# Expert steps placed later within the steps of an interleaved attention and expert loop

### What is the reference?

```python
xn = _layernorm(x)
# attention: 16 heads, 128 + 64 features each, causal
attn = einsum('bhqd,bhkd->bhqk', q_full, k_full) * scale
attn_weights = softmax(where(causal, attn, -inf))
out = einsum('bhqk,bhkd->bhqd', attn_weights, v) @ w_o
# experts: 64, the best 8 of each token, at most 64 tokens for each expert
gate = einsum('ech,ehf->ecf', xb, w_gate)
up = einsum('ech,ehf->ecf', xb, w_up)
yb = einsum('ecf,efh->ech', silu(gate) * up, w_down)
x = x + attention(xn) + experts(xn)
```

### What was edited?

Within a step, the expert part moves behind the scores. In odd steps TensorE runs scores, values, expert products and transposes of probabilities; in even steps scores, transposes of probabilities and expert transposes. ScalarE and VectorE follow that order. ScalarE copies the high half of an output in the step of its values, not at the start of the next one. GpSimd fetches the rows of the next experts one step later.

```diff
@@ GpSimd
-                if g % 4 == 0 and 0 < p < PAIRS - 1:
+                if g % 4 == 1 and 0 < p < PAIRS - 1:
                     fetch((p + 1) % 4, p + 1)
@@ ScalarE
             for g in range(UNITS):
-                if g % 2 == 0 and g > 0:
-                    o_high(g // 2 - 1)
-                experts(g)
                 if g + 2 < UNITS:
                     exps(g + 2)
+                if g % 2 == 1:
+                    o_high(g // 2)
+                    experts(g)
                 if g + 1 < UNITS:
                     pt_out(g + 1)
-            o_high(UNITS // 2 - 1)
+                if g % 2 == 0:
+                    experts(g)
```

### Where does the old version spend its time?

One profiled execution on the slowest core, in us unless ns is written; L12 is line 12 of the kernel. 1 busy time (PEld: TensorE's weight loads), 2 busy tenths in 40 slices (PEclk: granted clock), 3 DMA queues, 4 the chain that ended last, 5 costly groups with the idle time before them and its releaser, 6 DMA issues.

```text
span 590.4 us, 12483 instructions
## 1 busy us (share of the span) xinstructions
PE 544.1 (92%) x4010; PEld 353.5 (60%) x4010; DVE 417.6 (71%) x1114; ACT 337.7 (57%) x1059; POOL 325.8 (55%) x461
## 2 busy tenths in 40 slices
PE   2979988999899699999999999989999899998995
PEld 2645554555455466566655667556676566766885
DVE  5657745989899686777777777777877777774111
ACT  2765643656667665766656666566666666764000
POOL 0033014988789735666654666546675464764553
PEclk9995557999999999999999999999999999999999
DMA  8995643000000232343432434333343333421764
GB/s 273 210 377 181 115 84 105 2 2 1 0 0 1 14 92 61 83 103 81 101 81 62 104 79 107 77 84 86 75 108 75 98 74 73 105 38 19 226 212 134
DMA packets 76009, 56.11 MB, mean 95 GB/s; under 512 B 28592, under 2 KB 74544, under 8 KB 75696
## 3 DMA queue, kind: packets, MB, share of 16 engines
q1 hardware_dynamic: 68816, 45.51, 27.6%
q0 software_dynamic: 6144, 9.44, 9.3%
q10 hardware_dynamic: 992, 0.43, 0.3%
HBM read 38.86 MB, written 13.34 MB: 88 GB/s over the span
## 4 chain that ended last, share of the span: by engine, by line
PE 49%; DVE 7%; issue 5%; POOL 5%; ACT 1%; DMA 1%; POOLq 0%; SPq 0%; DVEq 0%
PE psum L1166 13%; PE psum L1155 13%; PE psum L1134 5%; PE psum L1136 4%; PE psum L1135 4%; PE psum L1186 4%; DVE small L923 3%; POOL work L507 2%; PE psum L1196 2%; POOL work L509 2%; PE psum L1138 1%; PE psum L1179 1%; DVE work L940 1%; DVE queries L857 1%; DMA first_by_slot<-first_tokens 1%
## 5 line engine op out<-in xcount | busy, mean ns | idle before, releaser
L459 POOL TENSOR_SCALAR work<-work,small 128x32 f32<-128x32 f32 (+15 forms) x224 | 112.5, 515 | 127.5 <-DVE small L929 127.4
L648 ACT ACTIVATE work<-psum,small 128x512 f32<-128x512 f32 (+3 forms) x256 | 133.0, 533 | 3.8 <-DVE small L923 3.0
L656 ACT ACTIVATE work<-psum 128x512 f32<-128x512 f32 (+3 forms) x128 | 57.0, 445 | 109.9 <-PE psum L1155 109.7
L1155 PE MATMUL psum<-constants,work 128*128 128x128 f32 x640 | 97.0, 282 | 0.6 <-DVE work L940 0.3
L923 DVE TENSOR_REDUCE small<-psum 128x2 f32<-128x832 f32 (+15 forms) x128 | 92.0, 718 | 6.9 <-PE psum L1138 6.3
L1166 PE MATMUL psum<-work,values 128*64 128x256 f32 x640 | 83.2, 389 | 9.0 <-DVE work L940 8.9
L1155 PEld LDWEIGHTS psum<-constants,work 128*128 128x128 f32 x640 | 68.0, 141 | 29.3 <-issue 19.4
L1102 PE MATMUL psum<-work 128*128 128x512 f16 x320 | 81.9, 390 | 3.4 <-issue 3.4
L940 DVE COPY work<-psum 128x512 f32<-128x512 f32 (+3 forms) x128 | 61.7, 482 | 22.4 <-PE psum L1155 21.2
L1134 PE MATMUL psum<-keys_t,queries 128*128 128x448 f16 (+15 forms) x256 | 70.6, 281 | 1.7 <-DVE queries L857 1.4
L1136 PE MATMUL psum<-keys_t,queries 128*128 128x448 f16 (+15 forms) x256 | 69.9, 279 | 0.0
(11 more groups left out here) (140 smaller groups left out, 946.0 us busy)
## 6 DMA issues: line engine op xcount, KB each, us to landing
work<-in_L_ffn_w_gate_dram SPq DMA_DIRECT2D x32, 192.0 KB, 2.5
work<-in_L_ffn_w_up_dram SPq DMA_DIRECT2D x32, 192.0 KB, 2.7
work<-in_L_ffn_w_down_dram SPq DMA_DIRECT2D x32, 192.0 KB, 3.1
moe_sums<-queries SPq DMA_DIRECT2D x1, 4224.0 KB, 16.8
work<-moe_sums SPq DMA_DIRECT2D x32, 128.0 KB, 2.3
queries<-in_L_attn_h_dram SPq DMA_DIRECT2D x4, 512.0 KB, 8.7
queries<-in_L_attn_w_o_dram SPq DMA_DIRECT2D x1, 2048.0 KB, 29.1
token_rows<-work SPq DMA_DIRECT2D x1, 2048.0 KB, 21.6
```

Source lines behind the costliest of these rows:

```text
L459: pool.tensor_scalar(x, x, rinv[:, g % 4, s:s + 1], 1.0, ALU.mult, ALU.mult).then_inc(s_nrm[s], 1)
L648: ins = act.activation(PR[g % 4][:, s, 0:n], bank[:, 2 * (g % 2) + s, 0:n], ACT.Exp, bias=nmax[:, g % 4, s:s + 1], accum_out=sums[:, g % 4 ...
L656: act.activation(PT[:, c, 1, 0:n], bank[:, 5, 0:n], ACT.Copy).then_inc(s_pte[1], 1)
L1155: ins = pe.transpose(bank[:, 4 + s, k * P:(k + 1) * P], PR[g % 4][:, s, k * P:(k + 1) * P], ident)
```

### How long did it take before?

| what | value |
|---|---|
| median of 3 runs | 592.4 us (590.66 to 595.14) |
| the profiled execution | 592.17 us, span 590.4 us |
| TensorE (PE) busy | 544.1 us, 92% of the span |
| VectorE (DVE) busy | 417.6 us, 71% |
| ScalarE (ACT) busy | 337.7 us, 57% |
| GpSimd (POOL) busy | 325.8 us, 55% |

### Did it help?

New time over old: 1.0615, so slower.

The kernel after the change takes 627.01 us (626.79 to 634.92, 4 runs) against 592.5 us (590.66 to 595.14, 4 runs): a ratio of 1.0615 with a 95% interval of 1.0569 to 1.0662. By the two medians it is 34.5 us slower, a ratio of 1.058; three of the four runs after the change lie within 0.4 us of each other.

What follows compares the result with a forecast made beforehand. The matmul engine (TensorE) was taken to set the pace; 1.2 us more per long and short pair, about 0.9 us over 32 pairs, made 28 us in all, giving 620 us, between 603 and 636.

Steps and rivals of the forecast that it cites:

- the copy end 2.2 us after the gate products: Every second odd step: VectorE's copy of the next transposes, behind the gate chain, ends about 2.2 us after the gate products.
- TensorE's wait at the transposes: After about 1.7 us of transposes and large scores, TensorE waits some 0.5 us for VectorE's copy to free the bank.
- the row maximum start 0.9 us late: The row maximum following the copy on VectorE slips by 0.5 us and by the leftover subtraction, some 0.9 us in all.
- the remaining 0.4: The leftover subtraction on VectorE, which with the 0.5 us wait makes the row maximum some 0.9 us late.
- From the row maximum to the short values: From the row maximum's start to the values takes 1.99 us, of which TensorE already idles 0.83 us.
- the chain (379.84 to 381.71): VectorE's gate chain, with ScalarE's exponential, takes 1.87 us; before the change it runs under the long value products.
- The sum: 1.2 us more per pair of long and short query tiles, less for medium: about 0.9 us over 32 pairs, 28 us.
- The lost filling: The wait ahead of the values grows because down products no longer fill it; no separate size given.
- The counterforce: Earlier high-half copy mostly removes VectorE's 30.8 us wait; if the 8.5 us value waits vanish too, 584 us; chance of faster 0.07.

### Why was the prediction right, and what its sum left out?

**The main cause.** The loss of 34.5 us comes from the gate and up products being put behind the long values. VectorE takes its operations in the order of its program, and its chain for the gate stands there ahead of its copy of the transposed probabilities. Once the products come late, VectorE stands idle for the exponential and then runs the chain (398.14 to 399.94), and TensorE's next transposes wait for the bank (28.4 us in all, 0.3 before). With the gate products alone moved ahead of the values, VectorE's order untouched, the kernel took 596.65 us: the ratio to the kernel before fell from 1.0615 to 1.0055. With the chain cut from four operations to one, the kernel after took 595.71 us, 31.3 us less; the same cut in the kernel before was worth 2.5 us. VectorE's standing at the head of the chain, 43.0 us in all, is not the price by itself: it was still 43.0 us with the short chain. The price is the length of a chain that starts late and has the copy behind it.

The Trainium skill, "TensorE: Matmul & The Clock Gate", section "Architectural detail: the array is 16× 32×32, not 1× 128×128", says that ScalarE and VectorE are strict first-in, first-out queues. The trace agrees: VectorE's copy began at 399.86, after the chain, while ScalarE had copied the other bank of the same transposes at 398.21.

**The mechanism, step by step.** For a long tile the prediction had the copy end 2.2 us after the gate products; in the trace it was 2.33 us (397.81 to 400.14). TensorE's wait at the transposes was put at 0.5 us and was 0.83 (399.45 to 400.28). It had the row maximum start 0.9 us late; the scores ended at 399.45 and it began at 400.39, 0.94 us later (0.04 us in the kernel before). That this came out so close is in part luck: the copy ended 0.69 us after the scores, not 0.5, and the subtraction behind it put the row maximum off by 0.25 us more, not by the remaining 0.4. From the row maximum to the short values it had 1.99 us; it was 1.97 (400.39 to 402.36). One reading was off, and nothing in the sum hangs on it: before the change the chain (379.84 to 381.71) lies mostly under the large scores, as the long values begin only at 381.10.

```profile
381.10 1.95 PE L1166 MATMUL psum<-work,values 128*64 128x256 f32 x16
```

**The sum.** The prediction took 1.2 us for each pair of a long and a short tile and 0.9 us as the average of 32 pairs. The chain of waits shows the starts of two long values in a row, in the kernel before and in the one after:

```profile
381.17 1.88 PE psum L1166 x16
...
392.14 1.88 PE psum L1166 x16
```

```profile
395.28 1.88 PE psum L1170 x16
...
407.44 1.88 PE psum L1170 x16
```

The period grew from 10.97 to 12.16 us, by 1.19. So the long pairs were sized right. Over 32 pairs the measured loss is 34.5 / 32 = 1.08 us each, so the sum of 28 us was 6.5 us short. The larger part of that was no term of the sum: in three pairs TensorE's clock fell (below), and from long values to long values they took 1.3, 1.5 and 1.4 us more than the same tiles of the last sequence at the full clock, 4.2 us in all. Without them the loss is some 30.3 us, or 0.95 us for each pair, so the average of 0.9 us was nearly right. The measured 627.0 us lies within the range of 603 to 636 us, 7 us above the 620 us forecast.

**The lost filling.** The prediction let the wait ahead of the short values grow because the down products no longer fill it, without a price of its own; beside the 0.9 us of the late row maximum, its 1.2 us for a long pair leave 0.3. With the gate products put back ahead of the values and the down products left where the change had put them, that wait is 1.16 us (0.83 before, 1.20 after the change), and the long values of two tiles follow each other after 11.26 us (381.48 to 392.74), 0.29 more than before. In the whole kernel 3.0 us of loss remained, and the value products' waits came to 13.1 us against 8.5 before. So lost filling costs about 0.3 us in a long pair at most, and some 3.0 us in all, where the chain runs early; what it costs while the chain is late was not measured alone.

**The counterforce.** The prediction's way to a faster end was VectorE's 30.8 us of waiting for the high half of the outputs. With the earlier copy of that half and the later fetch alone, that wait fell to 0.9 us and the kernel took 593.59 us against 593.2. It was slack: the wait went and the time did not move.

**What stays open.** How the last 3.0 us split between the lost filling and the rest wasn't tried, and what makes the clock fall in some rounds and not in others wasn't found. Putting back only the row transposes and down products (643.92 us), or only the gate products and hidden transposes (627.38 us), doesn't tell: each made one expert step directly follow the one that feeds it, and TensorE then waited 15.1 and 19.7 us for ScalarE's copy in between.

### What carries over to other kernels?

When an operation moves on the engine that sets the pace, look at what its consumer stands in front of on the other engines: an in-order engine hands a late operand on to every copy queued behind it. Put a product whose result feeds a long chain ahead of a long independent stretch (here 1.9 us of values), so that the chain runs under it. And when a change is taken apart, see that no half puts a producer and its consumer side by side: the time of such a half holds a new wait as well.

### What did the runs show of the hardware?

**The clock fell in three rounds of the kernel after.** In the loop of the kernel before and in that of the kernel with the gate products ahead of the values, the granted clock is 1.00 in each of six stretches from 236 to 545 us. In the kernel after it is 0.97 from 300 to 350 us and 0.93 from 400 to 450. Four stretches of 4 us in the second of these (length, then TensorE, weight loads, VectorE, ScalarE and GpSimd busy, the granted clock as a share of full speed, DMA share, GB/s):

```profile
408.00:412.00 4.00, 3.55 (x32) 2.04 (x26) 2.24 (x7) 2.25 (x7) 1.73 (x3) 1.00 0.23 54
412.00:416.00 4.00, 2.49 (x19) 1.42 (x19) 3.15 (x10) 2.27 (x7) 1.57 (x2) 0.82 0.19 46
416.00:420.00 4.00, 4.00 (x31) 3.43 (x30) 2.41 (x6) 1.76 (x6) 2.10 (x3) 0.76 0.43 107
420.00:424.00 4.00, 4.00 (x36) 2.48 (x35) 1.74 (x5) 1.90 (x9) 2.10 (x5) 1.00 0.21 30
```

After two waits of TensorE, of 0.81 and 1.15 us, the clock falls to the lower of its two levels (1.2 of 2.4 GHz) for part of the second and third stretch; eight transposes begun at 416.15 took 1.94 us instead of about 1.09. The long values of two tiles followed each other after 13.46 us there (407.37 to 420.83), and the same two tiles of the next sequence, at the full clock, after 11.94 (501.81 to 513.75): 1.5 us for this one fall. The other two falls lie here:

```profile
322.00:326.00 4.00, 4.00 (x28) 3.43 (x25) 2.40 (x7) 1.87 (x8) 2.51 (x2) 0.57 0.51 148
...
428.00:432.00 4.00, 4.00 (x27) 3.10 (x24) 2.27 (x6) 1.56 (x6) 2.19 (x2) 0.57 0.54 148
```

The two waits don't bring the fall by themselves. In the next sequence the same ones passed at the full clock:

```profile
412.36 0.42 PE L1159 MATMUL psum<-constants,work 128*128 128x128 f32 x2 [0.81 <-DVE work L941]
...
414.36 1.01 PE L1170 MATMUL psum<-work,values 128*64 128x256 f32 x4 [1.15 <-DVE work L941]
...
506.80 0.42 PE L1159 MATMUL psum<-constants,work 128*128 128x128 f32 x2 [0.81 <-DVE work L941]
...
508.80 0.65 PE L1170 MATMUL psum<-work,values 128*64 128x256 f32 x4 [1.15 <-DVE work L941]
```

And the kernel with only the row transposes and down products put late kept a clock of 1.00 in all six stretches, with TensorE busy 42.1 us of the 50 from 300 us on, against 42.6 in the kernel after. So a wait can have a second, smaller price, in some rounds only. The slowest of the four runs of the kernel after, 634.92 us, had a mean granted clock of 0.933, the other three 0.946 to 0.948.

**A reciprocal is dear for its size.** On 128x96 elements it took VectorE 0.75 us, a product of the same shape 0.26. The Trainium skill, "VectorE: DVE Perf Modes", section "First, the fixed hardware budget", says that the reciprocal is an iterative divide with a repeat count of 8. The trace shows it the longer operation, by a factor of 2.9 with fixed costs included; it does not show the repeats.
